# Products of zeros in TensorE's pauses between the first FiLM product and the second batch's convolution

### What does this kernel compute?

```python
# 1: cross attention with FiLM, a long convolution (S4D) and a feed-forward
c_t = top32_softmax_mean_over_heads(Q K^T) @ V * text_mask
x = layernorm(x_text)
scale_in, shift_in = split(c_t @ W_film_in + b_film_in)
x = x * (1 + mod_gate * scale_in) + mod_gate * shift_in
y = irfft(rfft(x) * rfft(K))[:L] + x * D_skip
y = film_out(y); xt = x_text + y
xt = xt + gelu(layernorm(xt) @ W1 + b1) @ W2 + b2
x = x + tanh(g_xattn[0]) * layernorm(xt)
# 2: mixture of 8 experts, top 2 per token, all experts computed
x = x + tanh(g_ffn[0]) * sum_e combine[:, e] * (gelu(xf @ W1[e] + b1[e]) @ W2[e] + b2[e])
# 3: cross attention with 16 heads;  4: six layers of windowed attention and gated feed-forward
...
```

### What does the change do?

TensorE's program gets a helper that multiplies a 128x128 tile of zeros by itself into columns 0 to 127 of the half bank `pA[:, 1, :]`, n times. It is called in six places, 29 products in all. Its wait, for the last queries to be read out of that half bank, was met before. Nobody reads the results.

```diff
+            def array_kept_busy(n):
+
+                pe.wait_ge(A1b.sem, A1b.at("Q_out", B - 1))
+                for _ in range(n):
+                    pe.matmul(pA[:, 1, 0:128], zeros[:], zeros[:], start=True, stop=True)
+
...
             x0_film(0)
+            array_kept_busy(10)
             conv_forward(0)
+            array_kept_busy(4)
             conv_back(0)
+            array_kept_busy(3)
             x0_mean_turned(1)
             x0_film(1)
+            array_kept_busy(1)
             f0_turned(0)
             f0_up(0)
+            array_kept_busy(3)
             f0_down(0)
             conv_forward(1)
+            array_kept_busy(8)
             conv_back(1)
             context(0)
             route_turned(0)
```

### What does the profiler show before the change?

The page is one execution under the profiler, slowest core; times in us unless marked ns, Lnnn a source line. Parts: engine busy times, 40 slices in busy tenths (PEclk is TensorE's granted clock), DMA queues, the critical chain, the costliest instruction groups (busy, mean ns, idle before and its releaser), DMA issues.

```text
span 464.2 us, 10423 instructions; the slowest of 8 cores (462.0 to 464.2 us)
## 1 busy us (share of the span) xinstructions
PE 360.8 (78%) x3788; PEld 293.2 (63%) x3788; DVE 291.1 (63%) x744; ACT 259.8 (56%) x808; POOL 180.7 (39%) x191
## 2 busy tenths in 40 slices
PE   0041964598978688988898989898989899898784
PEld 0020832598776467876776777786777777677563
DVE  0888677534646878685757676666666666666612
ACT  5923111165753437584848584848576666666660
POOL 0028001335062405277545454453635162525330
PEclk9999999999999799999999999999999999999976
DMA  6996000000004100000700060005200330000000
GB/s 131 307 331 230 3 1 0 0 1 3 0 2 159 74 4 0 2 1 3 232 2 1 1 222 14 1 1 166 70 1 1 112 123 2 1 2 1 1 1 13
DMA packets 4310, 25.81 MB, mean 56 GB/s; under 512 B 955, under 2 KB 2212, under 8 KB 3236
## 3 DMA queue, kind: packets, MB, share of 16 engines
q1 hardware_dynamic: 4260, 25.14, 16.9%
HBM read 25.01 MB, written 0.13 MB: 54 GB/s over the span
## 4 chain that ended last, share of the span: by engine, by line
PE 50%; issue 20%; ACT 10%; POOL 10%; DVE 8%; DMA 1%; POOLq 0%; SPq 0%; DVEq 0%; ACTq 0%
PE pD L1107 5%; PE pA L1007 5%; PE pD L1100 4%; ACT arena L1321 4%; PE pC L1053 4%; POOL arena L644 3%; POOL arena L639 3%; PE pC L1046 3%; DVE arena L1637 3%; PE pC L1071 3%; PE pC L1062 2%; PE pD L983 2%; PE pC L1079 2%; PE pD L1032 2%; PE pD L990 2%
## 5 line engine op out<-in xcount | busy, mean ns | idle before, releaser
L644 POOL TENSOR_TENSOR arena<-arena,rsum 128x512 f32<-128x512 f32 x48 | 49.6, 1042 | 93.7 <-DVE rsum L1714 93.6
L1637 DVE TENSOR_TENSOR arena<-pC,tables 128x1024 f32<-128x1024 f32 x48 | 58.6, 1224 | 19.0 <-ACT arena L1314 18.8
L639 POOL TENSOR_TENSOR arena<-arena 128x512 f32<-128x512 f32 x48 | 60.9, 1273 | 12.7 <-DVE arena L1637 12.7
L1046 PE MATMUL pC<-xsT,WL 128*128 128x128 f32 x384 | 50.4, 280 | 10.7 <-DVE arena L1637 9.0
L1046 PEld LDWEIGHTS pC<-xsT,WL 128*128 128x128 f32 x384 | 45.6, 191 | 15.5 <-issue 14.8
L1321 ACT ACTIVATE arena<-pB,nm 128x128 f32<-128x128 f32 x96 | 34.9, 413 | 2.1 <-DVE nm L1702 2.0
L1321 ACT ACTIVATE arena<-pA,nm 128x128 f32<-128x128 f32 x96 | 34.3, 394 | 0.0
L1283 ACT COPY arena<-pC 128x512 f32<-128x512 f32 x24 | 14.1, 586 | 34.9 <-PE pC L1053 34.9
L1314 ACT ACTIVATE arena<-pC 128x512 f32<-128x512 f32 x48 | 30.6, 640 | 4.4 <-PE pC L1046 3.7
L1702 DVE TENSOR_REDUCE nm<-pB 128x4 f32<-128x512 f32 x24 | 16.4, 686 | 24.1 <-PE pB L1007 24.1
L1053 PE MATMUL pC<-WL,xsT 128*128 128x512 f32 x48 | 26.2, 628 | 3.8 <-DVE arena L1637 3.8
(11 more groups left out here) (322 smaller groups left out, 973.8 us busy)
## 6 DMA issues: line engine op xcount, KB each, us to landing
WL<-w_l SPq DMA_DIRECT2D x6, 2624.0 KB, 10.6
arena<-mw SPq DMA_DIRECT2D x1, 2048.0 KB, 14.7
WL<-mw SPq DMA_DIRECT2D x1, 2048.0 KB, 21.5
W<-w SPq DMA_DIRECT2D x1, 972.0 KB
R<-r SPq DMA_DIRECT2D x1, 840.0 KB, 11.4
W<-w SPq DMA_DIRECT2D x1, 568.0 KB, 12.6
rope_sb<-rope SPq DMA_DIRECT2D x1, 384.0 KB
B<-l_b SPq DMA_DIRECT2D x1, 384.0 KB
```

The costliest lines, as they stand in the source:

```text
L639: pool.tensor_tensor(r[:, 4 * x + 1 + half, :], r[:, 4 * x + 1 + half, :], r[:, 4 * x + 3 * (1 - half), :], ALU.add).then_inc(done[f"{name ...
L644: pool.tensor_tensor(prob[:, 4 * g:4 * g + 4, :], prob[:, 4 * g:4 * g + 4, :], rsum[:, in_group(g)].unsqueeze(2).to_broadcast([T, 4, T]), ...
L1046: ins = pe.matmul(bank[name][:, 128 * c:128 * c + 128], weight(n, W_QKV + x * INNER + 512 * half + 128 * c, 128), xsT[:], start=True, stop ...
L1637: dve.tensor_tensor(out_, src, tab, ALU.mult).then_inc(done[f"{name}m{b}"], 1)
```

### How long did it take before?

| | us |
|---|---|
| median of 3 timed runs | 468.45 (466.53 to 469.22) |
| span of the profiled execution, slowest core (2) | 464.2 |
| spans of all cores | 462.0 to 464.2 |
| TensorE busy | 360.8 (78%) |
| TensorE's weight loads busy | 293.2 (63%) |
| VectorE busy | 291.1 (63%) |
| ScalarE busy | 259.8 (56%) |
| GpSimd busy | 180.7 (39%) |

### Faster or slower?

The edit saved 0.61% of the run time.

With the zero products the kernel takes 464.72 us, beside 467.73 us for the kernel before measured together with it: a ratio of 0.9939, with a 95% interval of 0.9919 to 0.9959. Measured once more, it took 465.14 us against 467.16 us, 0.9949 (0.9932 to 0.9966). So it is 2.0 to 3.0 us faster. In some executions, before and after, the cores of one die run slower and the time is longer (one of the six with the change took 506.3 us); the ratios leave these out.

The account below looks back on a forecast made before the run. A chain through all engines was taken to bound the span where the change acts; savings on a warm array summed to 3.6 us, so 468.45 us would become about 465.0 us, between 462.4 and 468.7 us.

Parts of the forecast that it names:

- that the array, once fast, would stay so: TensorE's array speeds up at about 99.6 us; with the pauses filled, that was expected about 25 us earlier.
- the way to a slower kernel: Zero products may not warm the array, or it falls back in 1 us pauses: about 469.5 us; chance of slower 0.07.
- up to 78 us: Before 78 us a warm array removes almost nothing, since VectorE is busy there with the second batch's top-k.
- up and down products: After 78 us, the feed-forward's up and down products get 1.8 us shorter together on a warm array.
- transposes, context and router products: Three transposes, the router product and the context products ahead of them get 0.9 us shorter on a warm array.
- half of the first expert's up product: In the expert stretch, where 16 records took 3.76 us, half of the first expert's up product gives 0.9 us.
- the sum by the first GELU of the experts: The terms sum to 3.6 us, and everything behind the expert stretch shifts rigidly.
- ScalarE's bound: From 96.2 us ScalarE is busy without a break (GELU, two 1.28 us table loads), so the experts give less than half.
- the 256 thin records at 47 us: 256 records of 8 columns, 7.00 us long without a pause, left the array slow; products of zeros may do the same.
- The fillers' own cost: The zero products cost little: cold, one takes 0.43 us, and ten fill 4.3 of the 4.66 us pause.
- One reading of the pauses: The groups other than the first ten cold zero products fit their pauses within 0.1 us.

### Why the time was forecast rightly, and which steps were not

**The main cause.** The kernel is faster by 3.0 us (0.9939, 0.9919 to 0.9959) because 128x128 products of zeros in the pauses that TensorE has between the first FiLM product and the second batch's convolution bring its array from 1.2 to 2.4 GHz earlier, so that some of the real products behind them run in about half the time (the backward convolution product at 90 us 0.46 us in place of 0.77 us). Thin zero products (16 x 8 results) for the same time in the same places brought nothing: 467.70 us against 467.54 us. It is not one group: the last group of eight alone gave 1.1 us (466.46 against 467.54 us), the other five alone 1.7 us (465.85 us). By the ratios these are 1.5 and 1.8 us, with overlapping intervals, so which of them brings more is open.

**The time.** 465.0 us was forecast, 464.72 us measured, within the range of 462.4 to 468.7 us; 3.45 us less than before were expected and 3.0 us came. That is nearer than the reasoning deserves, because a step of it missed: of 3.6 us summed up to the experts the trace of the slowest core shows 1.6 us, and part of the rest came in elsewhere, by luck.

**The step that failed: that the array, once fast, would stay so.** The prediction had it speed up "about 25 us earlier" and summed every product behind 78 us at the high clock. With the change it fell back on every core. On the slowest one it did speed up early (the first forward convolution product took 0.49 us in place of 0.80 us at 71 us), and then the granted clock was 0.50 from 78 to 86 us, 0.96 from 86 to 92 us and 0.72 from 92 to 98 us. Fast zero products take 0.24 us in place of 0.43 us and leave 1 to 1.8 us of several later pauses open; the prediction named that, but only as the way to a slower kernel.

The first group shows it most plainly. In the five profiled executions whose first group is ten 128x128 zero products, 27 cores came to it slow (the first FiLM product took 2.08 us); the group lasted 3.3 to 4.3 us, and the forward convolution product behind it took 0.49 us on all 27. The other 13 came to it fast (1.1 to 1.2 us); the group lasted 2.4 us, 3.3 to 3.5 us of the pause stayed open, and the same product took 0.60 to 0.80 us. Five of the 13 are in the first profiled execution of the change. Which cores came in fast was not set by any edit, so this is a comparison and not a test. The prediction had counted with slow zero products there, 4.3 us for ten.

With more zero products in the five later groups (10, 8, 7, 3, 4 and 13 for 10, 4, 3, 1, 3 and 8) the array stayed fast from 86 to 98 us on seven of eight cores of one execution, though on only three of another; the mean span of the cores fell by another 1.5 us where both kernels ran on one chip, and the three cores that never fell back reached the routing of the second batch element 4.2 us earlier than the mean before. The time itself followed less: 464.44 us (0.9934) against 465.14 us (0.9949) there, and 465.02 us (0.9950) in the other measurement, beside 0.9939 for the change. That the open pauses cause the later falls rests on this comparison, and it is not the whole account: five of those eight cores still fell near 80 us, and with the last group alone four cores kept the array fast through the experts' records (2.02 to 2.03 us) with no larger group. What else decides it stays open.

**The terms**, on the slowest core of each profiled execution (the times of the first FiLM product agree within 0.1 us):

| term of the sum | forecast | measured | why |
|---|---|---|---|
| up to 78 us | almost nothing | 0.4 to 0.5 us | the two convolution products, 0.3 us shorter each, do lie on the path, though VectorE was busy: the backward one began 0.41 us earlier, and all up to 90 us kept that |
| up and down products | 1.8 us | 0 | slow still, 2.08 us each (on six of the other cores the down product was faster, 1.16 to 1.83 us) |
| transposes, context and router products | 0.9 us | 0.9 us | fast here, from 90 to 92.9 us |
| half of the first expert's up product | 0.9 us | 0.35 us | slow again for most of it, 3.41 us for 16 records against 3.76 us |
| the sum by the first GELU of the experts | 3.6 us | 1.6 us | 96.21 to 94.60 us |

The first term, put at almost nothing, was mis-sized too, by the 0.4 to 0.5 us measured. On a core that stayed fast with more zero products, the up and down products took 1.16 us each, for 2.08 us, and the expert records 2.03 us: the sizes were right, for an array that stays fast.

**What came in for it.** Of the 3.0 us, 1.35 us are in the stretch of the change, as the mean of the cores, and 1.9 us in the whole of the profiled executions. 0.3 us of the difference come between 143 and 170 us, where both kernels have a spell at the half clock behind a wait of 3.8 us and the spell meets other products once the work arrives 1.35 us earlier. That is read from the timelines and was not tested. The other 0.3 us behind 170 us were not followed. The last 1.1 us are not in the two traces. The mean span of the profiled execution of before was 0.5 us under that kernel's average. Over the executions on record the span of the slowest core was 465.2 us before (28 executions, of a later measurement) and 462.7 us with the change (5), 2.5 us apart and not 1.8 us as in the two profiled ones; and the time stood 2.3 us above that span before and 2.0 us with the change. Why that second difference is there stays open; with the thin products, which won nothing, it was 2.0 us too. All of this lies within the interval (1.9 to 3.8 us). Measured a second time the gain was 2.0 us.

**ScalarE's bound** was right as far as the runs show it. On a core whose 16 expert records took 2.03 us in place of 3.76 us, 1.7 us less, the way from the first expert product to the second batch element's routing became 0.9 us shorter (19.3 us for 20.2 us), as forecast for that half.

**The other side.** The prediction's way to a slower kernel was that zero products would act as the 256 thin records at 47 us, which left the array slow. Full-size products of zeros do not: 78 thin zero products of 4.33 us left it slow where ten full-size ones of 3.3 to 4.3 us made it fast. The fillers' own cost was nothing, as forecast: counted from the first FiLM product, no real product began more than 0.05 us later than before on the slowest core. One reading of the pauses was off, without effect: slow, the eight products of the last group need 3.4 us by the prediction's 0.43 us each, and the pause was 3.21 us, so 0.2 us too short and not within 0.1 us. With that group alone the backward convolution still began 4.27 us after the forward one, as before.

**The two levels and their record.** The same kernel is fast at different points on different cores: with the change, five cores were slow at 72 us and fast at 75 us, while core 4 was fast until 76 us. The Trainium skill ("TensorE: Matmul & The Clock Gate", section "What's actually happening") says that the gate's ratio takes two values, half and full, and that its activity window runs freely, so that the same kernel warms at different points in different runs. In this stretch the traces agree. The recorded clock can be wrong: before, on core 2, it was 1.00 over 16 us, in which eight records took 2.07 us, against 1.06 us later at the same 1.00. The Trainium skill (same page, section "Seeing it yourself") warns of that for the recorded clock events, and this trace agrees.

### What carries over to other kernels?

The length of a product hung here on what TensorE had done before it (0.49 us behind a filled pause, up to 0.80 us behind an open one or thin products): compare the length of equal products along the timeline, and don't trust the recorded clock alone. Where a latency chain leaves TensorE pauses of 1 to 5 us, full-size products of zeros into a free bank can shorten the real ones. They halve in length when the array is fast, so a group sized for the slow array leaves the pause open, and here the array then fell back; groups sized for the fast array shortened the mean span by 1.5 us, but the time by no more than the noise. Look at every core, as the one that falls back sets the time. A gain or loss of some tenths of a microsecond far from a change may be a spell of the slow clock that meets other work; that is read from timelines here, not shown by a run.

### What did the runs show of the hardware that was not expected?

- **Zeros count, thin products do not.** On cores where the array came in slow, ten 128x128 zero products in 3.3 to 4.3 us brought it to the high clock (the product behind them took 0.49 us); 78 thin ones in 4.33 us did not (0.80 us). On the cores where it came in fast, the thin ones did not keep it so (0.79 to 0.80 us behind 4.2 us of them).
- **A third clock, 0.81.** In the four kernels that were profiled on one chip (each half of the groups alone, the thin products, more zero products), four to eight of the cores ran at a granted clock of 0.81 for a stretch between 106 and 128 us; in the other four profiled executions none did. Core 4 of the kernel with more zero products, windows view:

```profile
110.00:115.00 5.00, 4.17 (x30) 3.78 (x30) 1.31 (x4) 1.41 (x5) 2.02 (x3) 0.81 0.01 3
```

  Core 1 with the first five groups alone was at 0.81 from 112 to 127 us and took 29.43 us from the second routing to the last block, for 28.7 us on cores at 1.00. The Trainium skill ("TensorE: Matmul & The Clock Gate", section "Seeing it yourself") tells of a current limiter at 13/16 of the clock once three cores of a die run dense products; these traces show the value, and no run here tested the condition.
- **A late fall can take back an early gain.** In the second measurement with more zero products core 2 reached the second routing 46.83 us after its first FiLM product, but then needed 29.43 us to the last block, where the core before it needed 28.71 us. Its windows show the clock at 0.76 in a stretch that was at 1.00 in the kernel before:

```profile
127.00:134.00 7.00, 6.15 (x41) 6.18 (x42) 3.42 (x5) 3.32 (x11) 5.33 (x4) 0.76 0.01 2
```

  Four of its cores (2, 3, 5 and 7) had this spell, and all four needed 29.4 us; the four without it needed 28.7 us.
